# Edge loop of a graph layer: GpSimd forms the w3 product of both edge tiles, and VectorE's step is put in another order

## The chip, the core and the metric

The kernel runs on one core of a Trainium2 chip. The metric is the device time of one execution in microseconds (us). Three executions of the kernel before took 2268.56, 2272.66 and 2276.26 us; the median is 2272.66 us.

## What is computed

A graph layer over 1250 nodes and 40000 edges, followed by a mixture-of-experts feed-forward (top 2 of 8) over the nodes. The part that the change touches is the message of an edge. With 128 channels, each node row is split into a scalar part x0 (128 values) and a vector part x1 (3 x 128 values), and each edge has weights w1 to w4 (128 values each), a scalar sh0 and three numbers sh1:

```
w = ssp(edge_attr @ W_f1) @ W_f2 * (ssp(s0 @ W_s1) @ W_s2)
w1, w2, w3, w4 = jnp.split(w, 4, axis=-1)
out0 = w1 * x0e * sh0[:, None] + w4 * (jnp.einsum('eum,em->eu', x1e, sh1) / jnp.sqrt(3.0))
out1 = w2[:, :, None] * x0e[:, :, None] * sh1[:, None, :] + w3[:, :, None] * x1e * sh0[:, None, None]
out = jax.ops.segment_sum(edge_feat, edge_dst, num_segments=old_x.shape[0])
```

The product `w3 * x1e * sh0` of the last term is called v3 in the kernel: 384 numbers per edge.

## The kernel before

The program has three stages: `prepare` (sorting the edges into groups of nodes, node tables), `edges` (the edge loop) and `ffn` (routing and experts). The change is in `edges` alone.

`edges` takes the edges in 166 steps of 256, that is, two tiles t = 0 and 1 of 128 edges, one edge to a partition. It is pipelined by hand: each engine has a body for iteration s that works at different steps at once (VectorE makes the products of step s+3, the softplus of s+2, the split of s+1, the weights and outputs of s, and adds the sum of s-1). The order on an engine is the order in which its body is written; nothing reorders it. Engines are tied by counting semaphores, one per kind of result.

VectorE's body (line 750), in order: `split` (line 694, writes z), `weights` (674, two instructions, w of tile 0 and of tile 1, read from PSUM), `products` (681, prod), `total` (689, acc), `softplus` (700, ssp), `dot1` (706), `halves` (725, pair), `dot2` (710), `scalars` (720, u, written into feat), `second_vectors` (730, v3 of tile 1), `fourth` (736, w4), and `outputs` for tile 0 and tile 1 (746, three instructions each, written into feat). `weights`, `products`, `total` and `softplus` read one input from PSUM and one from SBUF; all the others read two tensors from SBUF.

GpSimd's body (line 643): `vectors(s)` (639, v3 of tile 0), then `gather(s+5)` (630, two indirect DMAs that fetch the node rows of step s+5), then `records(s+9)` (619, two indirect DMAs that fetch the edge records of step s+9). `vectors(s)` waits for w of tile 0 of step s and for `out1_done` of tile 0 of step s-1 (so that v3 may be overwritten). `gather` waits until the rows buffer is free; there are V = 6 of them. The last nine steps have no records left to fetch, and the last five no rows either.

TensorE makes, per step, sums, filters, transposes, `receivers` (873), `inner` (881 and 882, which wait for pair and for the ssp before), hidden, and again sums. ScalarE makes the activations. SyncE issues one table DMA a step.

Of the kernel before, what the change touches and what calls it, by code (L numbers as in the profile page):

```python
# [22 lines left out]
ALU = mybir.AluOpType  # L23
# [3 lines left out]
MUL = 128  # L27
# [9 lines left out]
ROW = 3 * MUL + 4 * MUL  # L37
# [12 lines left out]
def wait(eng, sem, value):  # L50

    if isinstance(value, int) and value <= 0:
        return
    eng.wait_ge(sem, value)
# [476 lines left out]
def edges(nc, a, keep, scratch):  # L531
# [3 lines left out]
    U, V, R = 5, 6, 10  # L535
    with ExitStack() as ctx:
        def sb(name, shape, dt=F32):
            return ctx.enter_context(nc.sbuf_tensor(name, shape, dt))
# [4 lines left out]
        def sem(name):  # L543
            return ctx.enter_context(nc.semaphore(name))
# [3 lines left out]
        rows = [sb(f"rows{k}", [128, 2, ROW]) for k in range(V)]  # L548
# [11 lines left out]
        w = sb("w", [128, 2, 4 * MUL])  # L560
# [3 lines left out]
        v3 = sb("v3", [128, 2, 3, MUL])  # L564
# [13 lines left out]
        q0_landed = [sem(f"q0_landed{k}") for k in range(U)]  # L578
        names = ("pad_set rows_set off_ready oh_ready tr_done recT_ready ohT_ready a_ready prod_ready pair_ready ip_ps "
                 "ip_ready hid_done abs_ready exp_ready ln_ready ssp_ready zc_ready z_ready f_ps s_ps fs_ready w_ready term_ready dot1_ready dot2_ready "  # L580
                 "u_ready v3_ready v3_second w4_ready out1_done tile_summed acc_done")
        S = {n: sem(n) for n in names.split()}
        block = ctx.enter_context(nc.Block())

        def exists(s):
            return 0 <= s < STEPS
# [5 lines left out]
        def group_of(eng, s):  # L592
            return eng.value_load(keep["step_group"][0:1, s:s + 1], min_val=0, max_val=G - 1)

        @block.sync
        def _(sp):
            def tables(s):
                k = s % U
                g = group_of(sp, s)
                wait(sp, S["hid_done"], s - U + 1)  # L600
                sp.dma_start(q0s[k][:, :, :].unsqueeze(1).bitcast(F32),
                             keep["tab"][:, bass.ds(g, 1), :, 3 * MUL:4 * MUL].bitcast(F32)).then_inc(q0_landed[k], 16)

            def body(s):
                if exists(s + 5):
                    tables(s + 5)
            iterations(body)

        @block.gpsimd
        def _(pool):  # L610
            for k in range(R):
                pool.memset(rec[k][:, :, REC:2 * HID], 0.0).then_inc(S["pad_set"], 1)
            pool.wait_ge(S["pad_set"], R)

            def records(s):
                wait(pool, S["out1_done"], 2 * (s - R + 1))
                wait(pool, S["oh_ready"], s - R + 1)
                for t in range(2):
                    pool.indirect_dma_start(  # L619
                        out=rec[s % R][:, t, 0:REC], out_offset=None, in_=a["rec"],  # L620
                        in_offset=bass.IndirectOffsetOnAxis(ap=keep["ids"][:, 2 * s + t:2 * s + t + 1], axis=0)
                    ).then_inc(rec_landed[s % U], 16)

            def gather(s):
                k = s % V
                pool.wait_ge(rec_landed[s % U], 32 * (s // U + 1))
                wait(pool, S["v3_second"], s - V + 1)
                wait(pool, S["term_ready"], 6 * (s - V + 1))
                for t in range(2):
                    pool.indirect_dma_start(  # L630
                        out=rows[k][:, t, :], out_offset=None, in_=scratch["rows"],
                        in_offset=bass.IndirectOffsetOnAxis(ap=rec[s % R][:, t, B_ID:B_ID + 1].bitcast(I32), axis=0)
                    ).then_inc(rows_landed[k], 16)

            def vectors(s):
                k = s % V
                pool.wait_ge(S["w_ready"], 2 * s + 1)
                wait(pool, S["out1_done"], 2 * s - 1)
                pool.tensor_tensor(v3[:, 0, :, :], rows[k][:, 0, 4 * MUL:ROW].rearrange("p (m u) -> p m u", m=3),  # L639
                                   w[:, 0, MUL:2 * MUL].unsqueeze(1).to_broadcast([128, 3, MUL]),  # L640
                                   ALU.mult).then_inc(S["v3_ready"], 1)

            def body(s):
                vectors(s)
                if exists(s + 5):
                    gather(s + 5)
                if exists(s + 9):
                    records(s + 9)
            for s in range(2):
                records(s)  # L650
            for s in range(5):
                gather(s)
                records(s + 2)
            for s in range(7, 9):
                records(s)
            for s in range(STEPS):
                body(s)

        @block.vector
        def _(dve):  # L660
# [5 lines left out]
            def weights(s):  # L666
                for t in range(2):
                    n = 2 * s + t
                    dve.wait_ge(S["fs_ready"], 2 * n + 2)
                    dve.wait_ge(S["s_ps"], n + 1)  # L670
                    if t == 0:
                        wait(dve, S["v3_ready"], s)
                        wait(dve, S["w4_ready"], s)
                    dve.tensor_tensor(w[:, t, :], ps_s[:, t, :], fs[:, t, :], ALU.mult).then_inc(S["w_ready"], 1)  # L674

# [8 lines left out]
            def total(s):  # L684
                g = group_of(dve, s)
                dve.wait_ge(S["tile_summed"], 2 * s + 2)
                wait(dve, S["acc_done"], s)
                acc_g = keep["acc"][:, bass.ds(g, 1), :]
                dve.tensor_tensor(acc_g, ps_sum[:, :].unsqueeze(1), acc_g, ALU.add).then_inc(S["acc_done"], 1)
# [23 lines left out]
            def scalars(s):  # L713
                k = s % V
                dve.wait_ge(S["w_ready"], 2 * s + 2)
                wv = w[:, :, :].rearrange("p t (a b u) -> p t a b u", a=2, b=2)[:, :, :, 0, :]
                x0 = rows[k][:, :, 3 * MUL:4 * MUL].unsqueeze(2).to_broadcast([128, 2, 2, MUL])
                wait(dve, S["tile_summed"], 2 * s)
                u = feat[:, :, :].rearrange("p t (b u) -> p t b u", b=5)[:, :, 0:5:4, :]
                dve.tensor_tensor(u, wv, x0, ALU.mult).then_inc(S["u_ready"], 1)  # L720

            def halves(s):
                dve.wait_ge(S["prod_ready"], s + 1)
                wait(dve, S["ip_ps"], s)
                dve.tensor_tensor(pair[:, :, :], prod[:, :, 0:MUL], prod[:, :, MUL:2 * MUL],  # L725
                                  ALU.add).then_inc(S["pair_ready"], 1)

            def second_vectors(s):
                k = s % V
                dve.tensor_tensor(v3[:, 1, :, :], rows[k][:, 1, 4 * MUL:ROW].rearrange("p (m u) -> p m u", m=3),  # L730
                                  w[:, 1, MUL:2 * MUL].unsqueeze(1).to_broadcast([128, 3, MUL]),
                                  ALU.mult).then_inc(S["v3_second"], 1)

            def fourth(s):
                dve.wait_ge(S["dot2_ready"], s + 1)
                dve.tensor_tensor(w4[:, :, :], dot[:, 1, :, :], w[:, :, 3 * MUL:4 * MUL], ALU.mult).then_inc(S["w4_ready"], 1)

            def outputs(s, t):
                c = s % R
                if t == 1:  # L740
                    dve.wait_ge(S["v3_second"], s + 1)
                if t == 0:
                    dve.wait_ge(S["v3_ready"], s + 1)
                    dve.wait_ge(S["u_ready"], s + 1)
                for m in range(3):
                    ins = dve.scalar_tensor_tensor(feat[:, t, (1 + m) * MUL:(2 + m) * MUL], feat[:, t, 4 * MUL:5 * MUL],  # L746
                                                   rec[c][:, t, SH + 1 + m:SH + 2 + m], v3[:, t, m, :], ALU.mult, ALU.add)
                ins.then_inc(S["out1_done"], 1)

            def body(s):  # L750
                if exists(s + 1):
                    split(s + 1)
                if exists(s):
                    weights(s)
                if exists(s + 3):
                    products(s + 3)
                if exists(s - 1):
                    total(s - 1)
                if exists(s + 2):
                    softplus(s + 2)  # L760
                if exists(s):
                    dot1(s)
                if exists(s + 3):
                    halves(s + 3)
                if exists(s):
                    dot2(s)
                    scalars(s)
                    second_vectors(s)
                    fourth(s)
                    outputs(s, 0)  # L770
                    outputs(s, 1)
            iterations(body)

        @block.scalar
# [795 lines left out]
```

## Time and profile before

| | us |
|---|---|
| median of three executions | 2272.66 |
| the profiled execution | 2271.71 |
| its span in the trace | 2270.0 |
| stage `prepare` and the ramp of the edge loop | about 0 to 245 |
| edge loop | about 245 to 1475 |
| routing and experts | about 1475 to 2270 |

Over the span TensorE is busy 89%, VectorE 81%, ScalarE 70% and GpSimd 48%. These are averages over stages with different limits; what the change is worth is read in the edge loop alone. On this profile an instruction's row gives its start, its duration, its engine and line, and in brackets how long its engine was idle before it and what ended that. Successive VectorE rows overlap by 0.07 to 0.08 us (an instruction starts before the one in front of it has drained), so the cost of an instruction in a full stream is the distance from its start to the next start, not its duration.

### The profile page before, as it was taken

What the parts mean: (1) busy time and instruction counts of PE and PEld (TensorE: products, weight loads), DVE (VectorE), ACT (ScalarE), POOL (GpSimd) and SP (SyncE); (2) the same over time, 40 slices, a digit from 0 to 9 for tenths busy, and PEclk for the clock granted to TensorE, in tenths of its full rate; (3) what the DMA queues carried; (4) which work ended last, traced back from release to release, by engine and by line L of the source; (5) the groups of instructions that cost most, each with busy time, mean ns of one, the idle gap of its engine ahead of it and who ended that gap; (6) DMA issues with size and microseconds to landing.
All of it is one profiled execution on the core that took longest, in us unless ns stands there. A gap on an engine that the chain in (4) does not pass through costs nothing. (4 is left out here: it accounts for less than half of the span.)

```text
span 2270.0 us, 43180 instructions
## 1 busy us (share of the span) xinstructions
PE 2013.9 (89%) x11752; PEld 1535.6 (68%) x11752; DVE 1832.6 (81%) x4295; ACT 1599.1 (70%) x4331; POOL 1097.7 (48%) x908
## 2 busy tenths in 40 slices
PE   2785999999999999999999999883699999999991
PEld 1564666666666666666666666473699999999991
DVE  8863799999999999999999999842466666666662
ACT  3985888888888888888888888610455565555550
POOL 0002788888888888888888888303000000000004
PEclk9877999999999999999999999955799999999995
DMA  2012544554454544444544545142666665656634
GB/s 69 19 33 79 152 151 147 146 150 142 151 149 149 146 147 143 153 145 148 149 147 145 152 146 146 49 160 65 246 219 202 209 205 198 218 193 211 205 119 145
DMA packets 128923, 337.55 MB, mean 149 GB/s; under 512 B 23212, under 2 KB 72681, under 8 KB 128729
## 3 DMA queue, kind: packets, MB, share of 16 engines
q0 software_dynamic: 46144, 169.09, 24.6%
q1 hardware_dynamic: 75159, 156.16, 21.3%
q10 hardware_dynamic: 7426, 10.08, 1.3%
q8 instruction: 76, 1.25, 0.2%
q14 instruction: 118, 0.97, 0.1%
HBM read 284.00 MB, written 29.99 MB: 138 GB/s over the span
## 5 line engine op out<-in xcount | busy, mean ns | idle before, releaser
L630 POOL DMA_INDIRECT rows<-node_rows,rec x332 | 482.2, 1452 | 77.5 <-issue 76.8
L619 POOL DMA_INDIRECT rec<-in_rec,ids x332 | 391.3, 1179 | 101.2 <-issue 53.6
L1467 PEld LDWEIGHTS ps_h<-xT,w 128*128 128x128 f32 x3264 | 408.9, 192 | 15.2 <-issue 4.0
L1467 PE MATMUL ps_h<-xT,w 128*128 128x256 f32 x3264 | 414.6, 283 | 4.0 <-DVE w L1406 4.0
L919 PE MATMUL ps_sum<-feat,oh 128*125 128x512 f32 x664 | 343.2, 599 | 7.1 <-DVE feat L746 7.1
L1330 POOL DMA_INDIRECT acc<-y_slots,slot x20 | 24.2, 1208 | 638.2 <-ACTq L1248 632.4
L808 ACT ACTIVATE term<-rows,rec 128x128 f32<-128x128 f32 x996 | 323.6, 392 | 0.0
L746 DVE SCALAR_TENSOR_TENSOR feat<-feat,rec,v 128x128 f32<-128x128 f32 x996 | 274.2, 338 | 0.0
L907 PE MATMUL ps_f<-w,z 64*128 64x512 f32 x664 | 242.4, 445 | 2.0 <-issue 1.9
L910 PE MATMUL ps_s<-w,z 64*128 64x512 f32 x664 | 242.3, 444 | 0.0
L1371 ACT ACTIVATE gate<-ps_h,raw 128x256 f32<-128x256 f32 x136 | 64.5, 474 | 251.3 <-PE ps_h L1467 251.3
L920 PEld LDWEIGHTS ps_sum<-w,oh 128*125 128x125 f32 x664 | 126.1, 190 | 162.8 <-issue 162.8
L1484 PE MATMUL ps_y<-w,act_a 128*128 128x512 f32 x816 | 214.4, 398 | 0.0
L674 DVE TENSOR_TENSOR w<-ps_s,fs 128x512 f32<-128x512 f32 x332 | 211.6, 675 | 0.0
L799 ACT ACTIVATE fs<-ps_f,rec 128x256 f32<-128x256 f32 x332 | 154.8, 466 | 61.9 <-PE ps_f L907 61.6
L639 POOL TENSOR_TENSOR v<-rows,w 128x384 f32<-128x384 f32 x166 | 168.9, 1017 | 37.7 <-DVE w L674 35.0
L881 PE MATMUL ps_hi<-ident,pair 128*128 128x128 f32 x664 | 145.6, 301 | 40.9 <-DVE pair L725 40.9
L681 DVE TENSOR_TENSOR prod<-ps_a,rows 128x768 f32<-128x768 f32 x166 | 156.2, 941 | 18.9 <-DMA rows<-node_rows,rec 12.4
L1406 DVE TENSOR_TENSOR w<-raw,w 128x1024 fp32r<-128x1024 f32 x136 | 165.7, 1219 | 0.4 <-ACT w L1342 0.4
L1484 PEld LDWEIGHTS ps_y<-w,act_a 128*128 128x128 f32 x816 | 144.0, 189 | 31.4 <-issue 5.8
L1426 DVE SCALAR_TENSOR_TENSOR act_f<-ps_h,raw,gate 128x256 f32<-128x256 f32 x136 | 65.4, 481 | 123.1 <-ACT gate L1371 123.0
L881 PEld LDWEIGHTS ps_hi<-ident,pair 128*128 128x128 f32 x664 | 100.4, 191 | 94.3 <-DVE pair L725 94.3
(237 smaller groups left out, 4523.0 us busy)
## 6 DMA issues: line engine op xcount, KB each, us to landing
raw<-in_wc SPq DMA_DIRECT2D x136, 769.0 KB, 4.3
q0s<-tab SPq DMA_DIRECT2D x166, 125.0 KB
x_slots<-zero_slots SPq DMA_DIRECT2D x17, 512.0 KB, 6.1
xs_tile<-x_slots SPq DMA_DIRECT2D x17, 512.0 KB
y_slots<-y ACTq DMA_DIRECT2D x17, 512.0 KB, 3.4
rec<-in_rec,ids POOLq DMA_INDIRECT x332
rows<-node_rows,rec POOLq DMA_INDIRECT x332, 4.2
x<-in_x SPq DMA_DIRECT2D x1, 2500.0 KB
```

Of the source, the lines that this page charges most:

```text
L619: pool.indirect_dma_start(out=rec[s % R][:, t, 0:REC], out_offset=None, in_=a["rec"], in_offset=bass.IndirectOffsetOnAxis(ap=keep["ids"][: ...
L630: pool.indirect_dma_start(out=rows[k][:, t, :], out_offset=None, in_=scratch["rows"], in_offset=bass.IndirectOffsetOnAxis(ap=rec[s % R][:, ...
L639: pool.tensor_tensor(v3[:, 0, :, :], rows[k][:, 0, 4 * MUL:ROW].rearrange("p (m u) -> p m u", m=3), w[:, 0, MUL:2 * MUL].unsqueeze(1).to_b ...
L674: dve.tensor_tensor(w[:, t, :], ps_s[:, t, :], fs[:, t, :], ALU.mult).then_inc(S["w_ready"], 1)
L746: ins = dve.scalar_tensor_tensor(feat[:, t, (1 + m) * MUL:(2 + m) * MUL], feat[:, t, 4 * MUL:5 * MUL], rec[c][:, t, SH + 1 + m:SH + 2 + m] ...
L808: act.activation(term[s % 2][:, m, t, :], rows[k][:, t, (4 + m) * MUL:(5 + m) * MUL], ACT.Copy, scale=rec[c][:, t, SH + 1 + m:SH + 2 + m]) ...
L881: pe.matmul(ps_hi[:, 2 + t, :], pair[:, t, :], keep["ident"][:, :], start=True, stop=False)
L907: f = pe.matmul(ps_f[:, :], z[0:64, t, :], keep["w2"][0:64, h, :], start=(h == 0), stop=(h == 1))
L910: ins = pe.matmul(ps_s[:, t, :], z[64:128, t, :], keep["w2"][64:128, h, :], start=(h == 0), stop=(h == 1))
L919: pe.matmul(ps_sum[:, :], oh[c][:, t, :], feat[:, t, 0:4 * MUL], start=(t == 0), stop=False)
L1467: ins = pe.matmul(ps_h[f % 4][:, h, :], w1[f % 4][:, i, at:at + 128], xT[k][:, x, c, :], start=(c == 0 and i == x), stop=(c == 3 and i == LO))
L1484: ins = pe.matmul(ps_y[j][:, :], act_a[f % 4][:, i, j * 128:(j + 1) * 128], w2[f][:, v, :], start=False, stop=(f == FC - 1 and i == LO))
```

## The change

GpSimd makes v3 of both tiles: `vectors(s, t)` is called for t = 0 and 1, each waiting for its own tile's w and its own tile's `out1_done` of the step before. VectorE's `second_vectors` is gone, with its semaphore `v3_second`; `outputs(s, t)` waits for `v3_ready` of its tile. `weights` may overwrite w of a tile when `v3_ready` has counted the same tile of the step before. `gather` waits for `u_ready` instead of `v3_second`. VectorE's body is put in this order: split, weights, products, total, halves, softplus, dot1, scalars, dot2, outputs of tile 0, fourth, outputs of tile 1.

```diff
             def gather(s):
                 k = s % V
                 pool.wait_ge(rec_landed[s % U], 32 * (s // U + 1))
-                wait(pool, S["v3_second"], s - V + 1)
+                wait(pool, S["u_ready"], s - V + 1)
                 wait(pool, S["term_ready"], 6 * (s - V + 1))
...
-            def vectors(s):
+            def vectors(s, t):
                 k = s % V
-                pool.wait_ge(S["w_ready"], 2 * s + 1)
-                wait(pool, S["out1_done"], 2 * s - 1)
-                pool.tensor_tensor(v3[:, 0, :, :], rows[k][:, 0, 4 * MUL:ROW].rearrange("p (m u) -> p m u", m=3),
-                                   w[:, 0, MUL:2 * MUL].unsqueeze(1).to_broadcast([128, 3, MUL]),
+                pool.wait_ge(S["w_ready"], 2 * s + t + 1)
+                wait(pool, S["out1_done"], 2 * s + t - 1)
+                pool.tensor_tensor(v3[:, t, :, :], rows[k][:, t, 4 * MUL:ROW].rearrange("p (m u) -> p m u", m=3),
+                                   w[:, t, MUL:2 * MUL].unsqueeze(1).to_broadcast([128, 3, MUL]),
                                    ALU.mult).then_inc(S["v3_ready"], 1)
 
             def body(s):
-                vectors(s)
+                vectors(s, 0)
+                vectors(s, 1)
...
                     dve.wait_ge(S["s_ps"], n + 1)
+                    wait(dve, S["v3_ready"], n - 1)
                     if t == 0:
-                        wait(dve, S["v3_ready"], s)
                         wait(dve, S["w4_ready"], s)
...
-            def second_vectors(s):
-                k = s % V
-                dve.tensor_tensor(v3[:, 1, :, :], rows[k][:, 1, 4 * MUL:ROW].rearrange("p (m u) -> p m u", m=3),
-                                  w[:, 1, MUL:2 * MUL].unsqueeze(1).to_broadcast([128, 3, MUL]),
-                                  ALU.mult).then_inc(S["v3_second"], 1)
-
...
             def outputs(s, t):
                 c = s % R
-                if t == 1:
-                    dve.wait_ge(S["v3_second"], s + 1)
+                dve.wait_ge(S["v3_ready"], 2 * s + t + 1)
                 if t == 0:
-                    dve.wait_ge(S["v3_ready"], s + 1)
                     dve.wait_ge(S["u_ready"], s + 1)
...
                 if exists(s - 1):
                     total(s - 1)
+                if exists(s + 3):
+                    halves(s + 3)
                 if exists(s + 2):
                     softplus(s + 2)
                 if exists(s):
                     dot1(s)
-                if exists(s + 3):
-                    halves(s + 3)
-                if exists(s):
+                    scalars(s)
                     dot2(s)
-                    scalars(s)
-                    second_vectors(s)
+                    outputs(s, 0)
                     fourth(s)
-                    outputs(s, 0)
                     outputs(s, 1)
```

## Rows read from the trace of the kernel before

**Rows 1.** The page, parts 1 and 5: VectorE's share, and its weights instruction.

```profile
PE 2013.9 (89%) x11752; PEld 1535.6 (68%) x11752; DVE 1832.6 (81%) x4295; ACT 1599.1 (70%) x4331; POOL 1097.7 (48%) x908
...
L674 DVE TENSOR_TENSOR w<-ps_s,fs 128x512 f32<-128x512 f32 x332 | 211.6, 675 | 0.0
```

**Rows 2.** Busy time per engine, 300 to 1400 us: PE, PEld, DVE, ACT, POOL, clock, DMA.

```profile
300.00:1400.00 1100.00, 1065.30 (x5786) 721.75 (x5787) 1100.00 (x2673) 969.18 (x2967) 938.11 (x743) 1.00 0.50 148
```

**Rows 3.** Timeline of VectorE, one step: start, duration, line, output and inputs.

```profile
1006.96 1.27 DVE L674 TENSOR_TENSOR w<-ps_s,fs 128x512 f32<-128x512 f32 x2
1008.16 0.94 DVE L681 TENSOR_TENSOR prod<-ps_a,rows 128x768 f32<-128x768 f32 x1
1009.02 0.67 DVE L689 TENSOR_TENSOR acc<-ps_sum,acc 125x512 f32 x1
1009.62 0.41 DVE L700 SCALAR_TENSOR_TENSOR ssp<-ps_hi,soft 128x256 f32<-128x256 f32 x1
1009.95 0.49 DVE L706 TENSOR_TENSOR dot<-term 128x256 f32<-128x256 f32 x1
1010.36 0.41 DVE L725 TENSOR_TENSOR pair<-prod 128x256 f32<-128x256 f32 x1
1010.70 0.41 DVE L710 TENSOR_TENSOR dot<-dot,term 128x256 f32<-128x256 f32 x1
1011.03 0.68 DVE L720 TENSOR_TENSOR feat<-w,rows 128x512 f32<-128x512 f32 x1
1011.63 0.56 DVE L730 TENSOR_TENSOR v<-rows,w 128x384 f32<-128x384 f32 x1
1012.11 0.41 DVE L736 TENSOR_TENSOR w<-dot,w 128x256 f32<-128x256 f32 x1
1012.45 1.65 DVE L746 SCALAR_TENSOR_TENSOR feat<-feat,rec,v 128x128 f32<-128x128 f32 x6
1014.02 0.47 DVE L694 SCALAR_TENSOR_TENSOR z<-ssp,is_lo,zc 128x256 fp32r<-128x256 f32 x1
1014.42 0.68 DVE L674 TENSOR_TENSOR w<-ps_s,fs 128x512 f32<-128x512 f32 x1
```

**Rows 4.** Timeline of GpSimd over two steps, the same stretch and the step before.

```profile
1000.50 1.01 POOL L639 TENSOR_TENSOR v<-rows,w 128x384 f32<-128x384 f32 x1
1001.67 0.98 POOL L630 DMA_INDIRECT rows<-node_rows,rec  x1 [0.16 <-issue]
1002.95 2.93 POOL L630 DMA_INDIRECT rows<-node_rows,rec  x1 [0.30 <-issue]
1006.19 1.67 POOL L619 DMA_INDIRECT rec<-in_rec,ids  x1 [0.30 <-DVE feat L746]
1008.16 0.95 POOL L619 DMA_INDIRECT rec<-in_rec,ids  x1 [0.30 <-issue]
1009.13 1.02 POOL L639 TENSOR_TENSOR v<-rows,w 128x384 f32<-128x384 f32 x1
...
1011.60 0.95 POOL L630 DMA_INDIRECT rows<-node_rows,rec  x1 [0.30 <-issue]
1012.85 1.02 POOL L619 DMA_INDIRECT rec<-in_rec,ids  x1 [0.30 <-issue]
1014.17 1.14 POOL L619 DMA_INDIRECT rec<-in_rec,ids  x1 [0.30 <-DVE feat L746]
1015.33 1.02 POOL L639 TENSOR_TENSOR v<-rows,w 128x384 f32<-128x384 f32 x1
```

**Rows 5.** Timeline of VectorE: the three outputs of tile 0, step before.

```profile
1004.98 0.86 DVE L746 SCALAR_TENSOR_TENSOR feat<-feat,rec,v 128x128 f32<-128x128 f32 x3
```

**Rows 6.** Timeline of GpSimd near the loop's end, where no records are fetched.

```profile
1425.57 3.10 POOL L630 DMA_INDIRECT rows<-node_rows,rec  x1 [0.30 <-issue]
1430.50 1.00 POOL L639 TENSOR_TENSOR v<-rows,w 128x384 f32<-128x384 f32 x1 [1.83 <-DVE w L674]
```

**Rows 7.** Waits of TensorE, 300 to 1400 us: us in total, times, longest.

```profile
PE ps_hi L881 <- DVE pair L725: 34.7, 148, 0.3
```

More of the change, by code:

```diff
@@ L580, in edges @@
                  "ip_ready hid_done abs_ready exp_ready ln_ready ssp_ready zc_ready z_ready f_ps s_ps fs_ready w_ready term_ready dot1_ready dot2_ready "
-                 "u_ready v3_ready v3_second w4_ready out1_done tile_summed acc_done")
+                 "u_ready v3_ready w4_ready out1_done tile_summed acc_done")
         S = {n: sem(n) for n in names.split()}
```

## Prediction

> **What bounds the kernel now.** I read the page's shares first [rows 1], then the busy times of the edge loop's steady stretch, then VectorE's and GpSimd's timelines of the same steps, then the waits. In the steady stretch VectorE is busy 1100 of 1100 us [rows 2], without one idle row, and each of its instructions starts a little before the last has drained [rows 3]. So VectorE's own stream sets the period there. The two weights instructions of a step occur 332 times, so there are 166 steps [rows 1]. The step shown runs from the start of w at 1006.96 to the next at 1014.42, 7.46 us [rows 3]; the other kind of step is 0.07 shorter, because its dot1 is not held up (below). The mean is 7.42 us. TensorE comes next: it waits only for pair, 34.7 us in 148 steps, 0.23 us a step [rows 7]; without that wait its step would be 7.42 - 0.23 = 7.19 us. ScalarE has more room (969 of 1100 us). GpSimd shows 938 of 1100 us busy and the rest as issue gaps [rows 2, 4], so on its face it has no room; what it really does is the core of this prediction.
>
> **VectorE's stream.** From start to start [rows 3]: w 0.60 twice, prod 0.86, acc 0.60, ssp 0.33, dot1 0.34 (0.41 here, of which 0.07 is a delay), pair 0.34, dot2 0.33, u 0.60, v3 of tile 1 0.48, w4 0.34, six outputs 1.57 (0.26 each), z 0.40. Undisturbed that is 7.39 us. The change takes out 0.48 and leaves 6.91 us. The reordering itself costs nothing as long as each input is ready. The closest pairs are prod to pair (prod ends 2.14 us after the start of w, pair would start at 2.66), dot1 to dot2 (u stands between), and dot2 to w4 (three outputs between). Pair now comes before ssp and dot1, at 2.66 instead of 3.40 us after w, so TensorE's wait for it goes; `inner` then waits for ssp, which ends at 3.41, earlier than pair did before (3.81). If nothing else happened, TensorE would be next to bind, at 7.19 us.
>
> **GpSimd's stream.** The pieces are [rows 4]: a v3 product 1.02 us and 0.15 to the next start; an indirect DMA 0.95 to 0.99 and a gap of 0.30. From 1009.13 to 1015.33 a whole step takes 6.20 us with 0.25 us of holding (1.02 and 1.14 against 0.95), so 5.95 us of work. The second product adds 1.01 (back to back) to 1.17 us (with the gap seen behind a product), giving 6.96 to 7.12 us; I take 6.96, as nothing but a tensor instruction follows. That is below 7.19, so GpSimd does not become the bound by its work alone. Its longer rows are waits in disguise. The gather row at 1002.95 ends at 1005.88; the third output of tile 0 ends at 1005.84 [rows 4, 5], and `vectors` of the next step waits for exactly that. The same happens in the loop's end with 3.10 us [rows 6], where there is nothing else to do. The record row at 1006.19 ends at 7.86, 0.23 after w of tile 0 (7.63), which is the other wait of `vectors`; the one at 1014.17 ends 15.31, 0.21 after the next w. I read this so: an indirect DMA that starts while GpSimd's queue already stands at a wait further on does not finish before that wait is over. After a first record DMA so held, a second one still has to run (0.30 + 0.95), so the product starts at about 1009.13, 2.17 us after the start of w; when the second one is held, the product starts at once, 0.9 us after w. The kernel before alternates between the two.
>
> With the change, take a step whose first product starts at 2.17. Products at 2.17 and 3.18, gathers at 4.4 and 5.7, first record at 7.0. The output wait has been met by then, the queue stands at the next w, so the first record DMA is held until 0.9 after the next w, the second runs until 2.14, and the next product starts at 2.16. The late position thus repeats in every step. From the early position (0.9) the second gather starts at 4.4, is held until the outputs at about 5.45, the first record follows at 5.8 and is held: the next step is late as well. So I expect the late position always.
>
> **The shared read path.** In the step shown, GpSimd's product runs 1009.13 to 1010.15 and VectorE's dot1, which should take 0.41, takes 0.49; its start falls inside the product [rows 3, 4]. Dot1 reads two tensors of SBUF. The weights, prod, acc and ssp, which read one from PSUM, show no such thing beside a product. Other way round, the record DMA at 1012.85 lasts 1.02 instead of 0.95 and starts 0.12 before the start of VectorE's third output (1012.97), while the gather at 1011.60, 0.03 before VectorE's next start, lasts 0.95 [rows 3, 4]: GpSimd's read of its indices waits for the end of a VectorE instruction that reads two SBUF tensors and then goes through. So I hold that a product and a two-SBUF-input instruction exclude each other, the first one keeping the path; a product keeps it for 0.90 us (9.95 + 0.07 for the end of dot1's delay, less 9.13).
>
> The Trainium skill says the same and speaks against this change: in "SBUF — State Buffer", section "Who interferes with whom", a VectorE instruction with two SBUF inputs contends with a GpSimd instruction that reads SBUF, and the one that issues second blocks fully. The trace shows 0.07 us of it in one place and no longer overlap. By that rule the sum is the one below; by a price of nothing it would be the fast rival's.
>
> **The sum.** Times from the start of w. First product 2.17, keeps the path to 3.07. Pair wants to start at 2.66 and starts at 3.07: +0.41. The second product is issued at 3.18, meets pair, and goes when ssp starts at 3.41; it keeps the path to about 4.26. Ssp is not held (3.41 to 3.74). Dot1 wants to start at 3.74 and starts at 4.26: +0.52. The rest runs on: u 4.60, dot2 5.20, outputs of tile 0 at 5.53, w4 6.32, outputs of tile 1 at 6.66, z 7.45, next w 7.84. Both products are there more than a microsecond before their outputs, so no semaphore adds to it. GpSimd's own 6.96 + 0.2 fits in 7.84 and its held record DMA absorbs the rest. The period is 6.91 + 0.41 + 0.52 = 7.84, that is +0.42 on 7.42. This holds for the steps with record DMAs, less a few of the ramp, some 155: +65 us. In the last nine steps GpSimd is early (its product starts 0.1 us after w of tile 0 ends [rows 6]), the products are over by 2.8, and a step takes 7.19 instead of 7.38: -2 us. The profiled execution's 2271.71 becomes about 2335 us; the median of the runs lies 0.95 above it, which gives **2336 us**.
>
> Bounds of the unknown price, that of an overlap longer than 0.1 us: at nothing, TensorE binds at 7.19. At the most, the second product follows the first without letting pair in; pair then starts at 4.09 (+1.43), dot1 is clear, and the period is 8.34. I take the middle because the rows show the path handed over at each instruction's end. The second bound is the gap between the products: 1.17 for 1.01 moves the second product by 0.16 and the sum by less than that, since it waits for pair anyway.
>
> **Rivals.**
> 1. *The fast side.* GpSimd settles in the early position (products 0.9 to 2.9 after w, under w, prod and acc, which leave the path free), or overlap is cheap. The point that decides is whether the first record DMA is already running when the outputs of tile 0 end; I find it 0.2 to 0.3 us too late from the early position. Then TensorE binds: 166 x (7.19 - 7.42) = -38 us, **2234 us**. For it: the pieces of GpSimd's step fit and the early position occurs in every second step now. Against it: the held record DMA.
> 2. *Alternation as now*, one step in two late: mean of 7.19 and 7.84 is 7.52, +0.10 x 155, **2288 us**.
> 3. *No gap for pair*, 8.34 a step: +0.92 x 155, **2415 us**.
> 4. *The change makes no difference*, because overlap costs about half of what I take and cancels the 0.48: about 2273 us.
>
> **How the numbers follow.** Forecast 0.48, fast 0.25, alternation 0.12, no gap 0.10, no difference 0.05. A difference below 0.3% (7 us) can't be told from none. Faster: 0.25 and a bit of the fourth, 0.27. Same: 0.08 with what lies between the cases. Slower: 0.65. The forecast's own range is 2310 to 2365. The range for 8 in 10 takes in the fast rival and stops below the third: 2230 to 2400. Cases of both signs are in it.
>
> **What would show it.** If I am right, the timeline of VectorE has a pair that lasts about 0.8 and a dot1 of about 0.9 us; the product on GpSimd starts 2.1 to 2.2 us after w in each step and the second shows 1.2 us; the first record DMA is long in every step, the second 0.95; TensorE has idle time before several lines and its share falls to about 0.92. If pair and dot1 are 0.41 and products start at 0.9, the fast rival holds, and then TensorE shows no idle time. If pair alone is long, by 1.4, the third does. The prediction is wrong at its root if v3 is waited for by the outputs (VectorE idle before line 746), which would mean that GpSimd's work is longer than its rows say.

## The result and the profile after

| | before | after |
|---|---|---|
| median | 2271.96 us | 2219.11 us |
| range of the executions | 2268.56 to 2276.26 | 2218.64 to 2219.74 |
| profiled execution, its span | 2271.71, 2270.0 | 2219.74, 2218.0 |
| start of the first and the last w | 242.5, 1465.9 | 242.4, 1412.4 |
| mean period (w to w) in the steady stretch | 7.42 | 7.10 |

The changed kernel is faster: 0.977 times the time before, interval 0.9758 to 0.9783. The prediction of 2336 us (2230 to 2400) was wrong, in sign too. All of the 53 us lie between the first and the last w: the edge loop takes 1170.0 instead of 1223.4 us.

The steady stretch of the kernel after; columns as in [rows 2]:

```profile
300.00:1350.00 1050.00, 1049.60 (x5773) 720.56 (x5772) 1049.63 (x2516) 965.57 (x2960) 888.32 (x888) 1.00 0.50 154
```

TensorE and VectorE are both busy in all of it, so the shares don't say which of them sets the period; the experiments do. The granted clock is 1.00 (2.4 GHz), as in [rows 2], so the clock explains nothing. VectorE's step in the kernel after, which answers to [rows 3]:

```profile
1002.65 1.27 DVE L675 TENSOR_TENSOR w<-ps_s,fs 128x512 f32<-128x512 f32 x2
1003.85 0.94 DVE L682 TENSOR_TENSOR prod<-ps_a,rows 128x768 f32<-128x768 f32 x1
1004.71 0.67 DVE L690 TENSOR_TENSOR acc<-ps_sum,acc 125x512 f32 x1
1005.31 0.59 DVE L726 TENSOR_TENSOR pair<-prod 128x256 f32<-128x256 f32 x1
1005.82 0.41 DVE L701 SCALAR_TENSOR_TENSOR ssp<-ps_hi,soft 128x256 f32<-128x256 f32 x1
1006.16 0.41 DVE L707 TENSOR_TENSOR dot<-term 128x256 f32<-128x256 f32 x1
1006.49 0.68 DVE L721 TENSOR_TENSOR feat<-w,rows 128x512 f32<-128x512 f32 x1
1007.09 0.43 DVE L711 TENSOR_TENSOR dot<-dot,term 128x256 f32<-128x256 f32 x1
1007.45 0.86 DVE L739 SCALAR_TENSOR_TENSOR feat<-feat,rec,v 128x128 f32<-128x128 f32 x3
1008.23 0.41 DVE L731 TENSOR_TENSOR w<-dot,w 128x256 f32<-128x256 f32 x1
1008.57 0.87 DVE L739 SCALAR_TENSOR_TENSOR feat<-feat,rec,v 128x128 f32<-128x128 f32 x3
1009.35 0.48 DVE L695 SCALAR_TENSOR_TENSOR z<-ssp,is_lo,zc 128x256 fp32r<-128x256 f32 x1
1009.75 0.68 DVE L675 TENSOR_TENSOR w<-ps_s,fs 128x512 f32<-128x512 f32 x1
```

From w to w it is 7.10 us. Against the 6.91 of the undisturbed stream only two distances are longer: pair to ssp is 0.51 where 0.34 is its cost (+0.17), and dot2 to the outputs is 0.36 for 0.33 (+0.03). Dot1 is 0.41: it isn't held at all. GpSimd in the same step, which answers to [rows 4]:

```profile
1003.62 1.98 POOL L639 TENSOR_TENSOR v<-rows,w 128x384 f32<-128x384 f32 x2
1005.77 0.99 POOL L630 DMA_INDIRECT rows<-node_rows,rec  x1 [0.16 <-issue]
1007.06 0.94 POOL L630 DMA_INDIRECT rows<-node_rows,rec  x1 [0.30 <-issue]
1008.31 1.15 POOL L619 DMA_INDIRECT rec<-in_rec,ids  x1 [0.30 <-DVE feat L739]
1009.76 0.94 POOL L619 DMA_INDIRECT rec<-in_rec,ids  x1 [0.30 <-DVE feat L739]
1010.72 1.97 POOL L639 TENSOR_TENSOR v<-rows,w 128x384 f32<-128x384 f32 x2
```

The products start 0.97 us after w in this and in nearly every other step, not at 2.17. The rows of 2.93 and 1.67 us are gone; the longest kind of row is 1.15, the first record DMA. It starts 0.08 us into w4 (1008.23) and ends 0.89 after the next VectorE instruction starts (1008.57 to 1009.46): it is held 0.20 by w4. The pieces, from start to start, add up to the period: 2.15 (products and gap), 1.29, 1.25, 1.45, 0.96, in all 7.10, of which 0.20 is holding; GpSimd's own work is 6.90. So each of the two streams is about 6.9 us of work and 0.2 us of waiting for the other at what I call the shared read path. The second product starts at 1004.58 (0.96 behind the first), keeps the path 0.90 us to 1005.48 and holds pair (1005.31) by 0.17; w4 holds the record DMA by 0.20, which sets where the next product comes. No semaphore wait is in this ring, and each engine looks simply busy.

In the last nine steps, where no records are fetched, the ring is open. GpSimd in that part of the kernel after:

```profile
1365.15 1.97 POOL L639 TENSOR_TENSOR v<-rows,w 128x384 f32<-128x384 f32 x2 [2.50 <-DVE w L675]
1367.27 1.05 POOL L630 DMA_INDIRECT rows<-node_rows,rec  x1
1368.63 0.95 POOL L630 DMA_INDIRECT rows<-node_rows,rec  x1 [0.30 <-issue]
1372.08 1.97 POOL L639 TENSOR_TENSOR v<-rows,w 128x384 f32<-128x384 f32 x2 [2.50 <-DVE w L675]
```

The step is 6.93 us there. And the gather that starts at 1368.63 is over in 0.95 us, although the queue behind it stands at the wait for w until 1372. By my reading of the long rows it should have lasted until then.

### The profile page after: what moved, and what is told of

Its sections match the earlier page's. It is cut to its first block and busy times, and to the rows that moved or that the text cites. A ratio compares the mean times of both kernels' runs of the same rounds, so it can differ in the third digit from the quotient of the medians.

```text
span 2218.0 us, 43345 instructions
## 1 busy us (share of the span) xinstructions
PE 1996.3 (90%) x11752; PEld 1535.3 (69%) x11752; DVE 1778.7 (80%) x4129; ACT 1597.7 (72%) x4331; POOL 1051.5 (47%) x1074
## 3 DMA queue, kind: packets, MB, share of 16 engines
q8 instruction: 76, 1.25, 0.2%
## 5 line engine op out<-in xcount | busy, mean ns | idle before, releaser
L619 POOL DMA_INDIRECT rec<-in_rec,ids x332 | 345.5, 1041 | 101.2 <-DVE feat L739 94.5
L630 POOL DMA_INDIRECT rows<-node_rows,rec x332 | 321.6, 969 | 78.1 <-issue 77.5
L639 POOL TENSOR_TENSOR v<-rows,w 128x384 f32<-128x384 f32 x332 | 327.8, 1013 | 32.2 <-DVE w L675 29.4
L739 DVE SCALAR_TENSOR_TENSOR feat<-feat,rec,v 128x128 f32<-128x128 f32 x996 | 287.3, 340 | 0.1
L864 PE MATMUL ps_a<-tab,ohT 125*128 x664 | 159.9, 363 | 0.1
L872 PE MATMUL ps_hi<-ident,pair 128*128 128x128 f32 x664 | 140.7, 294 | 2.8 <-DVE ssp L701 2.4
```

The costliest lines, as they stand in the source:

```text
L619: pool.indirect_dma_start(out=rec[s % R][:, t, 0:REC], out_offset=None, in_=a["rec"], in_offset=bass.IndirectOffsetOnAxis(ap=keep["ids"][: ...
L630: pool.indirect_dma_start(out=rows[k][:, t, :], out_offset=None, in_=scratch["rows"], in_offset=bass.IndirectOffsetOnAxis(ap=rec[s % R][:, ...
L639: pool.tensor_tensor(v3[:, t, :, :], rows[k][:, t, 4 * MUL:ROW].rearrange("p (m u) -> p m u", m=3), w[:, t, MUL:2 * MUL].unsqueeze(1).to_b ...
```

## Experiments

Medians are in us; the kernel before had 2272.71 beside the first four and 2273.20 beside the next three, 2276.51 beside the last two. A ratio is to the kernel before, with its 95% interval. Where a single execution is named, there is no interval.

**Product moved, order kept.** The kernel after with VectorE's old order.

```diff
-                if exists(s + 3):
-                    halves(s + 3)
                 if exists(s + 2):
                     softplus(s + 2)
                 if exists(s):
                     dot1(s)
-                    scalars(s)
+                if exists(s + 3):
+                    halves(s + 3)
+                if exists(s):
                     dot2(s)
-                    outputs(s, 0)
+                    scalars(s)
                     fourth(s)
+                    outputs(s, 0)
                     outputs(s, 1)
```

> The changed kernel with VectorE's step put back in the old order (softplus, dot1, halves, dot2, scalars, fourth, outputs of both tiles); GpSimd still makes both products. Shared path theory (GpSimd's read and a VectorE instruction with two SBUF inputs exclude each other): ssp now stands where pair stood, so the products, over 2.83 us after w, hold nobody up; VectorE's period is 6.91 plus at most 0.05, unless TensorE's wait for pair (now 3.67 after w) binds. About 6.95 to 7.0 us a step, 2200 to 2210 us, faster than the changed kernel's 2219. Theory that the reordering brought the gain: pair is late again for TensorE, 7.19 us a step, about 2234 us. Theory of the held DMA (an indirect DMA begun while GpSimd's queue waits does not end): products late in every step, 7.5 or more, 2290 us.

Measured: 2234.95 (2232.76 to 2236.90), ratio 0.9835 (0.9818 to 0.9851), period 7.18. The waits of the edge loop (us in total, times, longest), 300 to 1350 us:

```profile
DVE acc L690 <- PE ps_sum L912: 25.4, 145, 0.5
PEld ps_hi L873 <- DVE pair L726: 47.4, 147, 0.7
```

VectorE's timeline:

```profile
1008.11 0.94 DVE L682 TENSOR_TENSOR prod<-ps_a,rows 128x768 f32<-128x768 f32 x1
1009.24 0.69 DVE L690 TENSOR_TENSOR acc<-ps_sum,acc 125x512 f32 x1 [0.18 <-PE ps_sum L912]
```

Here pair is 3.6 us after w, TensorE's weight load waits for it (0.32 us a step), and VectorE's acc then waits for TensorE's sums: VectorE is idle for 0.18 us, and acc starts 1.13 us after prod instead of 0.86. 6.91 + 0.27 is 7.18. Moving the product alone brings 38 us of the 53, the order the other 16 on top of it. My own expectation, 2200 to 2210 us, missed this ring; the 2234 us of the rival expectation were met, though not its title, since most of the gain is the product's. The 7.19 us that I had worked out for TensorE shows up here, as a ring of TensorE and VectorE through a late pair, not as TensorE's own speed: after the change TensorE follows at 7.10, and at 6.92 below.

**Order changed, product kept on VectorE.** The kernel before with the new order, `second_vectors` between dot2 and the outputs.

```diff
                     total(s - 1)
+                if exists(s + 3):
+                    halves(s + 3)
                 if exists(s + 2):
                     softplus(s + 2)
                 if exists(s):
                     dot1(s)
-                if exists(s + 3):
-                    halves(s + 3)
-                if exists(s):
-                    dot2(s)
                     scalars(s)
+                    dot2(s)
                     second_vectors(s)
-                    fourth(s)
                     outputs(s, 0)
+                    fourth(s)
                     outputs(s, 1)
```

> The kernel before with VectorE's new order alone; the product of tile 1 stays on VectorE, between dot2 and the outputs. VectorE's own stream keeps its length (7.39 us a step), so if VectorE bound the loop, as the rows of before say, the time stays within 0.3% of 2272. If the gain came from pair being ready earlier for TensorE, a step falls to 7.19 and the time to about 2235 us.

Measured: 2280.44 (2276.99 to 2284.18), ratio 1.004 (1.0027 to 1.0052), mean period 7.49, just outside the 0.3% that I had allowed. GpSimd's and VectorE's timelines around one late product (w at 1014.70):

```profile
1011.08 2.25 POOL L630 DMA_INDIRECT rows<-node_rows,rec  x1 [0.30 <-issue]
1013.63 2.00 POOL L619 DMA_INDIRECT rec<-in_rec,ids  x1 [0.30 <-DVE feat L746]
1015.94 0.94 POOL L619 DMA_INDIRECT rec<-in_rec,ids  x1 [0.30 <-issue]
1016.90 1.02 POOL L639 TENSOR_TENSOR v<-rows,w 128x384 f32<-128x384 f32 x1
```

```profile
1017.36 0.85 DVE L725 TENSOR_TENSOR pair<-prod 128x256 f32<-128x256 f32 x1
1018.14 0.41 DVE L700 SCALAR_TENSOR_TENSOR ssp<-ps_hi,soft 128x256 f32<-128x256 f32 x1
```

The product starts 2.20 after w, and pair, due at 2.66, lasts 0.85 instead of 0.41: held 0.44. That is the first step of my sum, with the size that I gave it (0.41). Of 140 steps between 300 and 1350 us, 107 take 7.37 us, 29 have such a late product and take 7.81, and four take 8.39: there a gather lasts 4.90 us, the product starts 3.46 after w, and dot1 is held 1.02 although its row begins 0.13 us before the product's, so the row that starts first doesn't always get the path. By itself the new order puts pair where a late product hits it, and costs 8 us. Together with the second product it gains 16: then there is no late product to hit pair, and an early pair frees TensorE, which the experiment above showed waiting.

**Another buffer behind the wait.** The kernel before with two v3 buffers, so that GpSimd waits for the outputs of two steps ago, long met.

```diff
-                wait(pool, S["out1_done"], 2 * s - 1)
-                pool.tensor_tensor(v3[:, 0, :, :], ...
+                wait(pool, S["out1_done"], 2 * s - 3)
+                pool.tensor_tensor(v3s[s % 2][:, 0, :, :], ...
...
```

> The kernel before with two buffers for v3, so that GpSimd's product waits for the outputs of a step earlier, long past. Held DMA theory: nothing holds the second gather any more, its row falls from 2.93 us to 0.95 in every step. Shared path theory: the wait has nothing to do with it, the row stays at about 2.9 us in every second step and ends 0.90 us after the start of the first output. Time within 0.5% of the kernel before either way.

Measured in a single execution: 2274.09. GpSimd's timeline, and VectorE's first output of tile 0 and next w:

```profile
1003.68 2.93 POOL L630 DMA_INDIRECT rows<-node_rows,rec  x1 [0.30 <-issue]
1006.91 1.67 POOL L619 DMA_INDIRECT rec<-in_rec,ids  x1 [0.30 <-DVE feat L746]
```

```profile
1005.71 1.66 DVE L746 SCALAR_TENSOR_TENSOR feat<-feat,rec,v 128x128 f32<-128x128 f32 x6
1007.68 1.28 DVE L674 TENSOR_TENSOR w<-ps_s,fs 128x512 f32<-128x512 f32 x2
```

Both long rows are as long as before. The wait that I blamed for the first is taken away (the one that I blamed for the second, for w, is still there; the last nine steps above speak against that one). The first ends at 1006.61, 0.90 after the first output starts (1005.71), as the one of [rows 4] ends 0.90 after the first output of [rows 5]; and 1.67 of [rows 4] ends 0.90 after w starts (1006.96). Here too the second ends at 1008.58, 0.90 after w (1007.68). So I read these rows as a read held by VectorE, of the indices as I take it, plus 0.90 us of work. That it is the indices no run shows.

**One record DMA fewer.** From step 10 on only tile 0's records are fetched; tile 1 works on old records, so its right edges are left out of the output. The counts that wait for records are lowered to match.

```diff
-                for t in range(2):
+                for t in range(2 if s < R else 1):
                     pool.indirect_dma_start(
                         out=rec[s % R][:, t, 0:REC], out_offset=None, in_=a["rec"],
...
```

> The changed kernel with one of the two record DMAs of a step left out from step 10 on (tile 1 of these steps works on old records). GpSimd has 1.25 us less to do, so its products start as soon as w of tile 0 is there, 0.75 us after the start of w, and end before pair. Shared path theory: pair falls from 0.58 to 0.41 us and a step from 7.10 to 6.92 us, 28 us less, about 2191 us. If TensorE bound the changed kernel's loop at 7.10 (it shows no idle time there), nothing changes: 2219 us.

Measured: 2191.38 (2187.23 to 2194.0), ratio 0.965 (0.9634 to 0.9666), period 6.92. Groups of the edge loop (busy us, mean ns, idle before):

```profile
L730 DVE TENSOR_TENSOR pair<-prod 128x256 f32<-128x256 f32 x152 | 64.2, 422 | 0.0
L643 POOL TENSOR_TENSOR v<-rows,w 128x384 f32<-128x384 f32 x303 | 298.7, 1007 | 157.2 <-DVE w L679 157.2
```

With 1.25 us less on GpSimd its products start as soon as w is there (0.76 us after its start), pair is free, and VectorE runs its 6.92. TensorE waits for next to nothing and follows; it shows busy for 1049.3 of 1050 us at 6.92 as it did at 7.10, so its busy time was no sign that it set the pace. The expected 2191 us were met. So the 0.17 to 0.20 us that separate the kernel after from 6.92 come with GpSimd's load of 6.90, not from VectorE or TensorE alone.

**The late position by force.** The kernel of the experiment above with a write-only fill on GpSimd ahead of the products, which moves them without reading SBUF.

```diff
                 pool.wait_ge(S["w_ready"], 2 * s + t + 1)
+                if t == 0:
+                    pool.memset(pad[:, :], 0.0).then_inc(S["pad_set"], 1)
```

> The kernel with one record DMA a step (e4), and ahead of GpSimd's first product of each step a write-only memset of 128x1300 numbers, begun once w of tile 0 is there (about 1.2 us). It puts the products where the forecast had them, about 2.0 us after the start of w in each step, while GpSimd's own work stays near 6.9 us. Shared path theory: pair waits for the first product (about +0.3 to 0.4), dot1 for the second (+0.4 to 0.6), a step takes 7.6 to 7.9 us against 6.92 of e4, 2295 to 2345 us; the forecast's price was right and only its place was wrong. If an overlap is cheap, a step stays under 7.2 us, about 2230 us.

Measured: 2289.03 (2286.66 to 2291.33), ratio 1.0066 (1.0049 to 1.0083), period 7.51. Timelines of GpSimd and of VectorE, w at 1006.59:

```profile
1007.34 1.19 POOL L644 MEMSET pad<- 128x1300 f32 x1 [0.50 <-DVE w L682]
1008.48 2.15 POOL L646 TENSOR_TENSOR v<-rows,w 128x384 f32<-128x384 f32 x2
```

```profile
1009.25 0.51 DVE L733 TENSOR_TENSOR pair<-prod 128x256 f32<-128x256 f32 x1
1009.69 0.41 DVE L708 SCALAR_TENSOR_TENSOR ssp<-ps_hi,soft 128x256 f32<-128x256 f32 x1
1010.02 0.89 DVE L714 TENSOR_TENSOR dot<-term 128x256 f32<-128x256 f32 x1
1010.83 0.68 DVE L728 TENSOR_TENSOR feat<-w,rows 128x512 f32<-128x512 f32 x1
```

The products start at 1.89, 0.28 earlier than the forecast's 2.17, and the time falls a little short of the range expected. Pair is held 0.10 and dot1 0.48, and 6.92 + 0.58 is 7.50. The path is handed over between the two products, since pair goes in between and the second one follows. This is the picture of my forecast, and it costs 98 us against the same kernel without the fill. So had GpSimd been late, the change would have been slower than the kernel before, by 0.7% at this position.

**Softplus ahead of pair.** The kernel after with these two exchanged, so that pair comes 0.33 us later.

```diff
-                if exists(s + 3):
-                    halves(s + 3)
                 if exists(s + 2):
                     softplus(s + 2)
+                if exists(s + 3):
+                    halves(s + 3)
```

> The changed kernel with ssp ahead of pair on VectorE. Ssp reads PSUM and can't be held by the products; pair comes at 3.0 us after w, the products end at about 2.85. Shared path theory: pair is 0.41 us again, VectorE's step 6.92, and GpSimd's own step (6.90 plus what its DMAs wait at the path) binds: 6.92 to 7.05 us a step, 2191 to 2212 us, faster than the changed kernel. If TensorE bound the changed kernel's loop: 2219 us.

Measured: 2207.33 (2203.59 to 2210.08), ratio 0.9714 (0.9698 to 0.973), period 7.02: 12 us faster than the kernel after, and the fastest of all that do the whole computation. Timelines of VectorE and of GpSimd, w at 1008.28:

```profile
1011.27 0.52 DVE L726 TENSOR_TENSOR pair<-prod 128x256 f32<-128x256 f32 x1
1011.71 0.41 DVE L707 TENSOR_TENSOR dot<-term 128x256 f32<-128x256 f32 x1
```

```profile
1009.52 1.98 POOL L639 TENSOR_TENSOR v<-rows,w 128x384 f32<-128x384 f32 x2
1014.20 1.06 POOL L619 DMA_INDIRECT rec<-in_rec,ids  x1 [0.30 <-DVE feat L739]
```

The products slip back to 1.24 after w and pair is held 0.11 instead of 0.17; the record DMA is held about 0.11 instead of 0.20. Both streams shorten together, as the ring would have it: 6.91 + 0.11 and 6.90 + 0.12.

**No product of tile 1 at all.** The kernel after without `vectors(s, 1)`; v3 of tile 1 stays zero.

```diff
                 vectors(s, 0)
-                vectors(s, 1)
...
```

> The changed kernel without the product of tile 1 on either engine (the outputs of tile 1 use zeros for it). It separates taking the product from VectorE from giving it to GpSimd. Shared path theory: GpSimd has a microsecond to spare, its product ends before pair, VectorE's 6.92 us a step binds, 2191 us, and the second product on GpSimd has cost the changed kernel 28 us. The long GpSimd rows of the kernel before (2.93 and 1.67 us) are gone if VectorE's own product of tile 1 made them; they stay if the order of waits on GpSimd made them.

Measured: 2190.62 (2188.02 to 2193.34), ratio 0.9633 (0.9617 to 0.9649), period 6.92. GpSimd waits 124.6 us for w in 151 steps (0.83 each), and its DMA rows are 0.97 and 1.07 us on the mean. The expected 2191 us were met. So the second product costs 28 us on GpSimd, and 90 on VectorE (2280.44 with the same order, late products counted in). Taking 1.0 us of product or 1.25 of DMA off GpSimd gives the same 6.92.

**A fill where VectorE's product stood.** In the kernel before, in the new order and in the old one, `second_vectors` becomes a write-only fill; v3 of tile 1 is zero.

```diff
-                dve.tensor_tensor(v3[:, 1, :, :], ...
+                dve.memset(v3[:, 1, :, :], 0.0).then_inc(S["v3_second"], 1)
```

> The kernel before with the changed kernel's order on VectorE, as in e2_order_alone, but VectorE's product v3 of tile 1 is replaced by a write-only fill of the same 384 numbers (v3 of tile 1 is left out of the computation). A step of VectorE should be 6.91 plus 0.35 to 0.5 us for the fill. Theory A, GpSimd's rows of 2 us and more need VectorE's own two-input product in the run of instructions ahead of the outputs: no row of a GpSimd DMA above 1.3 us, products on GpSimd start 0.8 to 1.3 us after w, pair undisturbed at 0.41, period 7.3 to 7.4, about 2255 to 2270 us. Theory B, they come from the room that GpSimd has in a step of 7.4 us, whatever VectorE does there: rows of 2 to 3 us in about half of the steps as in e2_order_alone, pair held by 0.44 in the late ones, period 7.45, about 2278 us.

> The kernel before in its own order with VectorE's product v3 of tile 1 replaced by the same write-only fill (v3 of tile 1 is left out). Theory A: the rows of 2.93 and 1.67 us on GpSimd are gone, its products start at one place in every step, period 7.25 to 7.4, about 2245 to 2268 us. Theory B: the alternation of 2.93 and 1.67 us rows stays as it is, and the product starts at 0.9 and 2.17 us after w in turn.

Measured in a single execution each: 2238.72 in the new order (period 7.23) and 2249.15 in the old (7.25). GpSimd's timeline in the old order, w at 1000.72 and 1007.97:

```profile
1001.65 1.02 POOL L639 TENSOR_TENSOR v<-rows,w 128x384 f32<-128x384 f32 x1
1002.82 0.98 POOL L630 DMA_INDIRECT rows<-node_rows,rec  x1 [0.16 <-issue]
1004.11 2.12 POOL L630 DMA_INDIRECT rows<-node_rows,rec  x1 [0.30 <-issue]
1008.90 1.02 POOL L639 TENSOR_TENSOR v<-rows,w 128x384 f32<-128x384 f32 x1
```

and VectorE's:

```profile
1004.05 0.44 DVE L725 TENSOR_TENSOR pair<-prod 128x256 f32<-128x256 f32 x1
1004.38 0.44 DVE L710 TENSOR_TENSOR dot<-dot,term 128x256 f32<-128x256 f32 x1
1004.72 0.70 DVE L720 TENSOR_TENSOR feat<-w,rows 128x512 f32<-128x512 f32 x1
1005.45 0.38 DVE L730 MEMSET v<- 128x384 f32 x1
```

Neither theory holds as I wrote it. In the old order a long row stays in every step (2.10 to 2.14 us), so VectorE's product isn't needed for it; but it ends 0.90 after 1005.33, close to the end of the last two-input instruction ahead of the fill, no longer at the outputs. With the long row always at the same place, the alternation is gone and the product is at 0.93 after w in each step. In the new order most rows are short (1.0 to 1.1), and 38 of 581 last over 2 us. The time in the new order is below both expected ranges. In both orders a long row starts 0.05 to 0.2 us into a two-input instruction, misses some boundaries between VectorE instructions and gets through at another. Which one lets it through isn't settled.

## Why the prediction was wrong

- **VectorE's stream of 6.91 us: right.** 6.92 where nothing holds it, in two experiments and in the loop's end.
- **GpSimd's work of 6.96: right within 0.06** (6.90), and right that it fits below 7.19.
- **A product keeps the read path 0.90 us, and a waiting VectorE instruction gets in between two products: right.** From the early position the second product starts 1.93 after w and keeps the path to 2.83; pair is due at 2.66 and is held 0.17. With a product at 2.20, pair is held 0.44 (forecast 0.41); with the products at 1.89, dot1 is held 0.48 (forecast 0.52 from 2.17). The other way round it was wrong: a waiting read of GpSimd doesn't get in at each boundary of VectorE's stream (rows of 2.93 and 4.90 us). The Trainium skill, "SBUF — State Buffer", section "Who interferes with whom", says that a VectorE instruction with two SBUF inputs and a GpSimd instruction that reads SBUF exclude each other, and the second to issue blocks fully; the runs agree for VectorE behind a product (0.17, 0.44 and 0.48 us), while GpSimd's rows of 2.93 and 4.90 us outlast several VectorE instructions, more than the one that was running.
- **"An indirect DMA that starts while GpSimd's queue already stands at a wait further on does not finish before that wait is over": this step failed.** It rested on two ends of rows that fitted to 0.04 and 0.23 us, and both ends fit something else to 0.01: the row ends 0.90 us after a VectorE instruction starts. The order of the waits already spoke against it: `vectors` waits for w first and for the outputs second, and w was there at 1007.63, so by this step the gather of [rows 4] would have lasted until then and not to 1005.88. With another buffer behind the wait the row is the same, and after the change a gather goes through in 0.95 while the queue waits. From this step came "first record held until 0.9 after the next w" and so "the late position repeats in every step". In place of that, the runs show the record DMA held by w4 alone (0.20), which is what the rows of before gave for the record DMA at 1012.85, and GpSimd's step is 6.90 + 0.20: it comes back to the same early place, so of the 0.93 us of holding in the sum (2.17 for the start of the product) 0.17 is left (0.97), and the period is 7.10 and not 7.84. The rows of before did not settle this, since other reads there miss boundaries; why the reads of the kernel after miss none stays open.
- **"TensorE would be next, at 7.19 us": mis-sized.** Taking a wait off TensorE's step gives a bound only while the rest of the step stays as it was. It fits the kernel in the old order (7.18), where pair is late; with pair early TensorE follows at 7.10, 7.02 and 6.92.
- **Rival 1 named the mechanism** (products under w, prod and acc) and what decides, but with 7.19 as its bound it came to 2234, where 7.10 over the 157 steps with records and 6.93 over the last nine give 2272 - 157 x 0.32 - 4 = 2218. It put its own decision wrongly too, by the same held DMA. Rivals 2 to 4 need late products; none is there. The signs that I had named for it came out but for pair, which shows 0.59 and not 0.41: dot1 is 0.41, the products start at 0.97, and TensorE shows no idle time.

## What to carry to other kernels

When two engines share a path and neither shows idle time, add up each one's own work (start to start, less what its rows have over the shortest row of the same kind) and look for the pair of holds that feed each other; here 6.91 and 6.90 us make 7.10. Moving an instruction by one place (pair behind the softplus, which reads PSUM) was worth 12 us, because what counts is what stands on VectorE while GpSimd reads. Before a long row is put down to a wait, test the other ends of it against the starts on the engine that shares its path, in the trace itself: the row here pointed there to 0.01 us. And read in the code which wait comes first.

## What the runs showed of the hardware

- An indirect DMA issued by GpSimd is 0.95 us when nothing holds it and shows the hold in its own row: 1.15 by w4, 1.67 and 2.93 in the kernel before, 2.12 with the fill. The Trainium skill, in the same section of "SBUF — State Buffer", says that a DMA "stalled" by VectorE was one that GpSimd had to issue; the trace agrees, and its numbers are these. The section adds that a `tensor_tensor` was not seen to stall a DMA; with the indirect DMAs here it does, since w4 is one (0.20 us).
- A held read isn't let in at each boundary of VectorE's stream: the row of 2.93 us outlasts the starts of dot2, u, v3 and w4 and gets through at the first output; one row reaches 4.90. Why there, and why other reads get in at the next boundary, stays open.
- VectorE's fill, which only writes, doesn't overlap with the instruction ahead of it: it starts 0.03 us after u ends (1005.42 to 1005.45), and so in every step of both kernels with a fill, where the instructions of the kernel before, all with inputs, start 0.07 to 0.08 before the end.
- The same product of 384 numbers per partition is 1.02 us on GpSimd (0.96 from start to start) and 0.55 on VectorE (0.48 from start to start). Moving it still pays where GpSimd has the room.
